# Four stages between the passes over edges of a graph network, put into one block each, by groups of seven node rows

## The chip, the cores and the metric

The kernel runs on one core of one Trainium2 chip. The core has five engines with queues of their own: TensorE (PE; its weight loads are shown as PEld), VectorE (DVE), ScalarE (ACT), GpSimd (POOL) and SyncE (SP). The metric is device microseconds of one execution. A time shown for a kernel is the median of several executions.

## What is computed

A graph of 6250 nodes with 64 features each and 200000 edges, sorted by destination, goes through four layers. Each adds its input and takes a layer norm:

```python
def _layernorm(x, eps=1e-05):
    m = mean(x); v = var(x)
    return (x - m) / sqrt(v + eps)

x = _layernorm(x + spline(x, ...))     # two spline convolutions, mean over destinations
x = _layernorm(x + attention(x, ...))  # below
x = _layernorm(x + gcn(x, ...))
x = _layernorm(x + softmax_attention(x, ...))

# attention: sums, means and maxima of weighted edge features, by source and by destination
cat = concatenate((out, opinion, inn, inn_opinion), axis=1)   # agg3 = mean*aw[0] + max*aw[1] + sum*aw[2]
return cat @ weight + bias
# gcn: three convolutions, then one product
x2 = relu(gcn_conv(x, w1, ...)); x3 = relu(gcn_conv(x2, w2, ...)); x4 = relu(gcn_conv(x3, w3, ...))
return concatenate([x, x4], axis=1) @ lw + lb
# softmax attention over the edges of a destination
z = x @ Wn; e = edge_attr @ We
score = leaky_relu((z @ att_src)[src] + (z @ att_dst)[dst] + e @ att_edge)
alpha = softmax of score over the edges of dst
return segment_sum((z[src] + e) * alpha, dst) + x
```

## The kernel before

**Layout.** Nodes lie in 128 partitions of 49 rows each. Edges lie in 128 chunks of 1568. A pass over edges (`spline_pass` twice, `attention_pass`, `source_pass`, `graph_pass` three times, `softmax_pass`) gathers rows of a table by GpSimd, step by step, and leaves running sums in memory. Behind each pass `complete_and_fetch` (line 245) joins the chunks' sums and lets GpSimd gather the 49 rows per node back, one gather for each row number. Its argument `beside` puts further work into the same block. With `groups` there is one semaphore for each seven gathers, so that work can start on a group of seven node rows when those have come.

**Blocks.** The program is a sequence of blocks. All engines meet at the end of a block. Within one, each engine has its own stream, and semaphores order them. `on_vector` adds a list of VectorE operations to a block, and `Chain`/`step` counts them.

**Products of node rows.** `dense` (line 84) treats 49 rows in seven groups of seven. For a group, ScalarE copies the input to `xin` (line 170), TensorE transposes it to `tp` in PSUM (line 207), VectorE copies that to `xt` (line 125), TensorE multiplies by the weights into `acc` (line 216), and VectorE adds a bias or another tile (line 133) or, without bias, ScalarE saves `acc` (line 177). Without `prepare` ScalarE copies one group ahead, and a product in a block of its own has two `acc` buffers where PSUM allows it. With `prepare` VectorE first makes the group's input, and its order is

```python
for i in range(GROUPS):
    prepare(dve, step, i, slice(i * G, (i + 1) * G))
    copy_out(i, i % 2)
    if i:
        add_bias(i - 1, (i - 1) % 2)
add_bias(GROUPS - 1, 0)
```

while TensorE's order is always turn(0), then turn(i+1), multiply(i). ScalarE's order with `prepare` is copy(0), then copy(i+1), save(i).

**Layer norm.** `layer_norm` (lines 403 to 437) runs eight VectorE operations, with one square root on ScalarE before the last two, over all 49 rows at once, or by groups when it has a `prepare`.

**The four places that the change touches.**
- *Beside the gathers behind the second spline pass* (lines 1996 to 2006): keys of the wide classes by VectorE, their turning by `turn_keys` (line 749: transposes on TensorE eight blocks of keys at a time, copies by ScalarE, one store by SP), then the layer norm by groups.
- *The sources' stage* behind the source pass (lines 2148 to 2169 and the first product behind it): beside the gathers VectorE combines the destinations' sums, multiplies them (`w_dst`), adds the layer's input, makes the keys of the class (`class_keys`, ten operations) and turns them. Then, in blocks of their own: `combine` of the sources' sums (lines 2099 to 2103), the product of the two inputs with `w_src` and `w_lab`, the layer norm, the product with `w1` of 16 columns. Then line 2201 begins the GCN's first table.
- *The GCN's end* (lines 2206 to 2270): beside the gathers behind the third convolution the product of `xs` with `lws[0]` and the one with `w3` (`prepare=own_part`). Then in blocks of their own relu of `x4` (line 2198), the product with `lws[1]`, the layer norm, two small products for the edge attention (`p_edge_att`), and a block with the product with `wns` (table of the softmax pass, stored by group), `split_wide` (VectorE splits the table into three parts in bfloat16, lines 740 to 742) and `spread_to_edges` (GpSimd scatters 49 rows of it, line 1009, each seven behind one saved group, then gathers `first_rows`, line 1013).
- *The very end*: beside the last gathers a product with `prepare`; then the layer norm, and `finish`, which stores the output by three DMAs.

Of the kernel before, what the change touches and what calls it, by code (L numbers as in the profile page):

```python
# [17 lines left out]
F32 = mybir.dt.float32  # L18
BF16 = mybir.dt.bfloat16
# [27 lines left out]
GROUP_SLOTS = 7  # L47
ON_CHIP = {16: 8, 32: 6}
# [34 lines left out]
def dense(nc, sig, xs, weights, out, width, store=None, bias=None, block=None, scope=None, prepare=None, ready=0):  # L83
# [7 lines left out]
    with ExitStack() as ctx:  # L91
# [8 lines left out]
        xin = [sb(f"xin{k}_", [P, G, d]) for k, d in enumerate(k_dims)]  # L100
        xt = [sb(f"xt{k}_", [d, G, P]) for k, d in enumerate(k_dims)]
        tp = [ctx.enter_context(nc.psum_tensor(f"tp{uid}_{k}", [P, 8, P], F32)) for k in range(K)]
        slot = next(s for s in (64, 128, 256) if width <= s)
        ACCS = 2 if 2 * K + slot // 32 <= 8 and block is None else 1
        acc = [ctx.enter_context(nc.psum_tensor(f"acc{uid}_{b}", [P, 8, slot], F32)) for b in range(ACCS)]
# [13 lines left out]
        def _(dve):  # L119
            def copy_out(i, b):  # L120
                dve.wait_ge(turned.sem, turned.base + i + 1)

                dve.wait_ge(product.sem, product.base + i - 1)
                for k in range(K):
                    ins = nc.vector.tensor_copy(flat(xt[k][b][:]), flat(tp[k][0:k_dims[k], 0:G, :]))
                ins.then_inc(turned_sb.sem, 1)
# [8 lines left out]
            if prepare:  # L135
                step = Chain(dve, dve_s.sem, dve_base)
                for i in range(GROUPS):
                    prepare(dve, step, i, slice(i * G, (i + 1) * G))
                    prepared[0] = (step.n - dve_base) // (i + 1)
                    copy_out(i, i % 2)  # L140
                    if i:
                        add_bias(i - 1, (i - 1) % 2)
# [5 lines left out]
            copy_out(0, 0)  # L148
# [10 lines left out]
        def _(act):  # L159
# [3 lines left out]
            def copy(i, b):  # L163

                act.wait_ge(turned.sem, turned.base + i - 1)
# [13 lines left out]
            if prepare:  # L179
                copy(0, 0)  # L180
# [6 lines left out]
            copy(0, 0)  # L187
# [558 lines left out]
def turn_keys(nc, sig, block, scope, key, keys):  # L746
# [5 lines left out]
    ps = scope.enter_context(nc.psum_tensor(f"p_keys{uid}", [P, 8, P], F32))  # L752
    pe_s, act_s, dve_s, moved = (sig[n] for n in ("pe_step", "act_step", "dve_step", "moved"))
    rounds = [range(k, min(k + 8, KEY_BLOCKS)) for k in range(0, KEY_BLOCKS, 8)]
# [16 lines left out]
    def _(act):  # L771

        nc.scalar.activation(turned[:, KEY_BLOCKS - 1, :], sig["ident"][:], ACT.Copy, scale=0.0).then_inc(act_s.sem, 1)
        for n, blocks in enumerate(rounds):
# [3 lines left out]
            ins = nc.scalar.activation(turned[:, whole[0]:whole[-1] + 1, :], ps[:, 0:len(whole), :], ACT.Copy)  # L778
# [969 lines left out]
def gnn(nc, out, x, src, dst, u, ew, labels, label_rows, attrs, spline1, root1, bias01, spline2, root2, bias02,  # L1748
# [3 lines left out]
    with ExitStack() as ctx:  # L1752
# [193 lines left out]
        with ExitStack() as tmp:  # L1946
# [6 lines left out]
            for k in range(2):  # L1953
# [7 lines left out]
                with ExitStack() as fetch:  # L1961
# [15 lines left out]
                    def beside(block, scope):  # L1977
# [13 lines left out]
                        else:  # L1991
# [12 lines left out]

                            on_vector(nc, sig, wide_keys, block)
                            turn_keys(nc, sig, block, scope, wide_key, wide_key_rows)
                            layer_norm(nc, sig, y, xs, block, scope, mean_and_own)
# [3 lines left out]
        src_key = rank  # L2011

# [6 lines left out]


        with ExitStack() as tmp:
# [3 lines left out]
            with ExitStack() as rows:  # L2025
                t1 = sb("t1", [P, J, 2 * C + 1], F32, rows)

                with ExitStack() as c2:
                    ps = c2.enter_context(nc.psum_tensor("p_label_att", [P, 512], F32))
                    block = c2.enter_context(nc.Block())  # L2030
                    act_s, pe_s, dve_s = sig["act_step"], sig["pe_step"], sig["dve_step"]

                    TABLE, SHIFTED, DEGREES, MASKED = dve_s.base + 4, dve_s.base + 6, dve_s.base + 9, dve_s.base + 11
# [9 lines left out]
                    def _(pe):  # L2043
# [4 lines left out]
                        nc.tensor.matmul(ps[0:2 * LABELS, C:2 * C], twt[:, LABELS:3 * LABELS], w_ef[:, 1, :], start=False, stop=True).then_inc(pe_s.sem, 1)  # L2048

                    @block.vector  # L2050
                    def _(dve):
# [15 lines left out]
                        assert step.n == DEGREES  # L2067
                        step(V.tensor_copy(tw_rows[:], repeat(twt[:, 0:LABELS], B)))
# [16 lines left out]
                        step(V.tensor_tensor(dinv[:], dinv[:], some[:], ALU.mult))  # L2085
                        dve_s.base = step.n

                    act_s.base += 2
                    pe_s.base += 2
# [55 lines left out]
            with ExitStack() as rows:  # L2145
                agg_src = sb("agg_src", [P, J, RUN], F32, rows)

                def of_destinations(block, scope):
                    combine(agg_dst, 1, LABELS, 0, r_dst, comb_dst, block)
                    dense(nc, sig, [comb_dst], [w_dst[:]], y, C, bias=b1[:], block=block, scope=scope, ready=sig["dve_step"].base)  # L2150
# [3 lines left out]
                def class_keys(step):  # L2154

                    in_class = flat(agg_dst[:])[:, 0:T]
                    step(V.tensor_copy(src_key[:, 0:T], src_lo[:, 0:T]))
                    for q in range(CLASSES - 1, 0, -1):
                        step(V.tensor_scalar(in_class, src_hi[:, 0:T], q * CLASS - 0.5, None, ALU.is_gt))
                        step(V.scalar_tensor_tensor(src_key[:, 0:T], in_class, float(P * q), src_key[:, 0:T], ALU.mult, ALU.add))  # L2160
                        step(V.scalar_tensor_tensor(src_hi[:, 0:T], in_class, -float(CLASS * q), src_hi[:, 0:T], ALU.mult, ALU.add))

                complete_and_fetch(nc, sig, (link_s, step_pen_s, use_pen_s), final, SUMS, RUN, fix_src, running_src, end_src, agg_src,
                                   beside=of_destinations)
                comb_src = agg_dst[:, :, 0:2 * C]
# [6 lines left out]

        with ExitStack() as tmp:
            widths = (16, 16, 32)
            t = [sb(f"gt{k}", [P, J, c], F32, tmp) for k, c in enumerate(widths)]
            agg = [sb(f"gagg{k}", [P, J, c], F32, tmp) for k, c in enumerate(widths)]
            x2, x3, x4 = sb("x2", [P, J, 16], F32, tmp), sb("x3", [P, J, 32], F32, tmp), sb("x4", [P, J, C], F32, tmp)
# [40 lines left out]
            convolve(0, lambda step: scaled(step, t[0], x2, 16), lambda block, _, own_part: on_groups(nc, sig, own_part, block))  # L2218
            convolve(1, second_table, lambda block, scope, own_part: dense(nc, sig, [agg[1]], [w2[:]], x3, 32, bias=gb[1][:], block=block, scope=scope, prepare=own_part))
            convolve(2, third_table, after_third)  # L2220
# [3 lines left out]
        if stop == 2:  # L2224
            return finish()


        with ExitStack() as tmp:
            t3 = sb("t3", [P, J, C + 2], F32, tmp)
            first_rows = sb("first_rows3", [P, C + 2], F32, tmp)  # L2230
            at_dst, begun = sb("at_dst", [P, T + 2 * B], F32, tmp), sb("begun3", [P, T], F32, tmp)
# [118 lines left out]
```

## Time and profile before

| what | value |
|---|---|
| median of three executions | 18977.52 us (18898.96 to 19062.78) |
| profiled execution, its own time | 18985.57 us |
| span of the profiled execution | 18983.8 us |
| granted TensorE clock, mean | 0.653 of full speed |
| busy: PE, DVE, ACT, POOL | 47%, 49%, 14%, 57% of the span |

The span is what the hardware profiler records of one execution, from its first instruction to its last; the execution's own time includes what lies around it. Shares of busy time are means over the whole; what a change in one stage is worth has to be read from the windows and the timeline of that stage.

### The profile page before, as it was taken

To read this page: it belongs to the slowest core of one execution; us is meant where nothing else is said; L and a number is where in the kernel's file an instruction comes from. 1 tells how busy PE (TensorE), PEld (TensorE's weight loads), DVE (VectorE), ACT (ScalarE), POOL (GpSimd) and SP (SyncE) were. 2 spreads that over 40 slices of the span, in tenths; PEclk is the share of its full clock that TensorE was granted. 3 is DMA by queue.
4 is the path that set the end of the run, shared out by engine and by line. 5 is a ranking of instruction groups with operands and counts; after the bars stand their busy time and mean duration, and the time that the engine had idled before them with its cause. 6 is when DMAs were issued, how large, how long until landed. Compare 5 with 4: busy or idle time off the path is not lost. (4 is left out here: it accounts for less than half of the span.)

```text
span 18983.8 us, 188390 instructions
## 1 busy us (share of the span) xinstructions
PE 8934.0 (47%) x54366; PEld 6001.8 (32%) x54366; DVE 9246.0 (49%) x20892; ACT 2657.9 (14%) x6925; POOL 10731.7 (57%) x10524
## 2 busy tenths in 40 slices
PE   4444444444420000000002547776776777678886
PEld 3333333333310000000000136665664333434333
DVE  4455533333334444444445954544544555466665
ACT  1222212222200000000001310000000111012221
POOL 5666656566556666666664015555554555366665
PEclk9555555555555555555555658887887888689897
DMA  2222212222222222222224731111111111022221
GB/s 71 63 63 62 63 54 79 81 81 80 80 63 78 82 88 78 83 83 88 81 80 143 273 115 30 31 31 28 30 31 27 32 33 32 21 55 62 61 60 51
DMA packets 631954, 1295.15 MB, mean 68 GB/s; under 512 B 219506, under 2 KB 366135, under 8 KB 606403
## 3 DMA queue, kind: packets, MB, share of 16 engines
q1 hardware_dynamic: 279776, 776.44, 11.8%
q0 software_dynamic: 337792, 456.35, 10.3%
q10 hardware_dynamic: 14337, 61.82, 0.9%
q8 instruction: 17, 0.28, 0.0%
q14 instruction: 32, 0.25, 0.0%
HBM read 623.75 MB, written 671.67 MB: 68 GB/s over the span
## 5 line engine op out<-in xcount | busy, mean ns | idle before, releaser
L520 POOL DMA_INDIRECT rows<-spline_table,index x3136 | 3231.9, 1031 | 1960.6 <-ACT index L538 1000.5
L907 PE MATMUL p_slots<-part,one_lo 128*128 128x208 bf16 (+1 forms) x25872 | 3666.7, 301 | 1234.7 <-issue 1081.1
L867 POOL DMA_INDIRECT rows<-gcn_table,index x2548 | 2516.2, 988 | 2510.2 <-DVE msg L985 1495.8
L907 PEld LDWEIGHTS p_slots<-part,one_lo 128*128 128x128 bf16 x25872 | 2571.8, 106 | 2329.1 <-issue 1635.9
L1103 POOL DMA_INDIRECT sent<-a_msg,a_place x1568 | 1583.8, 1010 | 1094.6 <-DVE a_run L1218 608.8
L1157 PE MATMUL a_p_score<-tw_att,a_label 128*128 128x16 f32 x196 | 59.0, 381 | 4279.5 <-DMA a_label<-in_labels 2019.1
L1513 PE MATMUL e_p_slots<-soft_part,e_one_lo 128*128 128x455 bf16 x8232 | 1782.3, 376 | 155.8 <-issue 154.1
L954 DVE TENSOR_TENSOR picked<-p_slots,one_hi 128x832 f32<-128x832 f32 (+1 forms) x588 | 686.9, 1168 | 2351.3 <-remote 1929.2
L1471 POOL DMA_INDIRECT e_rows<-soft_table,e_index x1176 | 1373.1, 1168 | 754.1 <-DVE e_msg L1624 401.9
L1095 POOL DMA_INDIRECT a_rows<-att_table,a_index x1568 | 1518.2, 968 | 484.8 <-issue 473.9
L625 PE MATMUL p_look<-seen,lo_tf 128*128 128x49 f32 x3136 | 907.2, 424 | 1186.2 <-ACT earlier L546 819.0
L1157 PEld LDWEIGHTS a_p_score<-tw_att,a_label 128*128 128x128 f32 x196 | 49.3, 311 | 4424.0 <-issue 3685.1
L695 DVE TENSOR_TENSOR picked<-p_look,one_hi 128x392 f32<-128x392 f32 x196 | 111.1, 567 | 2577.9 <-PE p_look L627 2036.5
L625 PEld LDWEIGHTS p_look<-seen,lo_tf 128*128 128x128 f32 x3136 | 802.5, 321 | 1249.6 <-ACT earlier L546 864.2
L1513 PEld LDWEIGHTS e_p_slots<-soft_part,e_one_lo 128*128 128x128 bf16 x8232 | 834.2, 102 | 1073.0 <-issue 403.2
L1187 DVE SCALAR_TENSOR_TENSOR a_xdst<-a_xdst,a_keep,a_begun 128x64 f32<-128x64 f32 x1568 | 448.1, 286 | 1146.2 <-DVE a_xdst L1187 543.5
L683 DVE SCALAR_TENSOR_TENSOR run<-run,keep,msg 128x65 f32<-128x65 f32 (+1 forms) x3136 | 895.9, 286 | 111.9
L607 PE MATMUL p_same<-lo_t 128*128 128x128 bf16 x1568 | 477.8, 305 | 890.9 <-issue 460.8
L1222 DVE SCALAR_TENSOR_TENSOR a_run<-a_run,a_pen,a_msg 128x128 f32<-128x128 f32 x1568 | 543.3, 346 | 595.8 <-DVE a_run L1218 405.4
L895 ACT ACTIVATE run_rows<-run 128x256 f32<-128x256 f32 (+1 forms) x294 | 230.1, 783 | 4239.2 <-DVE run L989 4101.3
L1218 DVE SCALAR_TENSOR_TENSOR a_run<-a_run,a_keep,a_msg 128x72 f32<-128x72 f32 x1568 | 455.4, 290 | 671.8 <-DVE a_run L1222 355.3
L546 ACT ACTIVATE earlier<-p_same 128x1280 bf16<-128x1280 f32 x392 | 484.9, 1237 | 1792.5 <-remote 1448.0
(425 smaller groups left out, 15674.8 us busy)
## 6 DMA issues: line engine op xcount, KB each, us to landing
running_dst<-a_run SPq DMA_DIRECT2D x98, 1600.0 KB
running_src<-s_run SPq DMA_DIRECT2D x98, 1600.0 KB
running<-e_run_rows SPq DMA_DIRECT2D x98, 656.0 KB
s_rows<-sent ACTq DMA_DIRECT2D x98, 584.0 KB
keys<-key_rows SPq DMA_DIRECT2D x200, 256.0 KB
running<-run SPq DMA_DIRECT2D x98, 520.0 KB
rows<-spline_table,index POOLq DMA_INDIRECT x3136
running<-run SPq DMA_DIRECT2D x98, 512.0 KB
```

The costliest lines, as they stand in the source:

```text
L520: pool.indirect_dma_start(out=rows[h][:, k, :], out_offset=None, in_=table, in_offset=offsets(index[h][:, k:k + 1])).then_inc(gathered[h], 16)
L546: nc.scalar.activation(flat(earlier[q % 2][:]), flat(p_same[:, 0:PAIRS, :]), ACT.Relu).then_inc(same_sb, 1)
L625: nc.tensor.matmul(p_look[:, kk, 0:J], lo_tf[q % 2][:, k, :], seen[q % 2][:], start=True, stop=False)
L683: step(nc.vector.scalar_tensor_tensor(run[h][:, k, :], before, keep[h][:, k:k + 1], msg[h][:, k, :], ALU.mult, ALU.add))
L867: pool.indirect_dma_start(out=rows[h][:, K + k, :], out_offset=None, in_=table, in_offset=offsets(index[h][:, k:k + 1])).then_inc(gathered ...
L907: ins = nc.tensor.matmul(to, one_lo[h][:, q, e:e + P], flat(part[:, q, :, :]), start=q == 0 and part_no == 0, stop=q == CLASSES - 1 and pa ...
L954: step(nc.vector.tensor_tensor(picked[g][:], slots(g), mask, ALU.mult))
L1095: pool.indirect_dma_start(out=rows[h][:, k, :], out_offset=None, in_=table, in_offset=offsets(index[h][:, k:k + 1])).then_inc(gathered[h], 16)
L1103: pool.indirect_dma_start(out=sent, out_offset=offsets(place[h][:, k:k + 1]), in_=msg[h][:, k, 0:SENT], in_offset=None).then_inc(scattered ...
L1222: step(nc.vector.scalar_tensor_tensor(run[h][:, k, SUMS:RUN], before[:, SUMS:RUN], pen[h][:, k:k + 1], msg[h][:, k, IN0:WIDE], ALU.add, AL ...
L1471: pool.indirect_dma_start(out=rows[h][:, K + k, :], out_offset=None, in_=table, in_offset=offsets(index[h][:, k:k + 1])).then_inc(gathered ...
L1513: ins = nc.tensor.matmul(p_slots[g][:, k, 0:Z * WIDE_CLASS], one_lo[h][:, q, e:e + P], flat(part[:, q, :, :]), start=q == 0 and part_no == ...
```

## The change

- A class `Norm` does the layer norm by groups in a block that exists already: six VectorE operations for each of the seven groups, a square root per group on ScalarE, and, as `group`, the last two operations of a group, which serve as `prepare` of the product that follows.
- A class `Bench` holds one set of `xin`, `xt`, `tp` and `acc` for all products of a block. The first copies of each product there wait for the whole product before it (`freed`).
- `class_keys` and the turning of its keys move from the sources' stage to the place behind the turning of the wide keys. `turn_keys` works on four blocks of keys at a time.
- The two edge attention products and their three VectorE copies move to the block that prepares the attention pass.
- The sources' stage becomes one block: the combination runs by groups as `prepare` of the product with two inputs, as soon as a group has come; `Norm` and the 16-column product follow in it.
- The GCN's end becomes one block: relu by groups is the `prepare` of the product with `lws[1]`; `Norm`, the product with `wns`, the split and the scatters follow in it. Tiles of the GCN are laid out anew for that.
- The last norm runs in the block of the last gathers, and SP stores the output by groups, two DMAs each, three for the first four groups.

The diff, cut to these parts:

```diff
+class Norm:
+    def __init__(self, nc, sig, block, scope, y, out, sq=None):
...
+            for cut in cuts:
+                step(nc.vector.tensor_reduce(s[:, cut], y[:, cut, :], AX.X, ALU.add))
+                step(nc.vector.tensor_scalar(s[:, cut], s[:, cut], 1.0 / C, None, ALU.mult))
+                step(nc.vector.tensor_tensor(y[:, cut, :], y[:, cut, :], spread(s[:, cut], C), ALU.subtract))
+                step(nc.vector.tensor_tensor(sq[:], y[:, cut, :], y[:, cut, :], ALU.mult))
+                step(nc.vector.tensor_reduce(s[:, cut], sq[:], AX.X, ALU.add))
+                step(nc.vector.tensor_scalar(s[:, cut], s[:, cut], 1.0 / C, 1e-5, ALU.mult, ALU.add))
+                variances.append(step.n)
...
+            for cut, made in zip(cuts, variances):
+                act.wait_ge(dve_s.sem, made)
+                nc.scalar.activation(self.std[:, cut], s[:, cut], ACT.Sqrt).then_inc(act_s.sem, 1)
...
+    def group(self, dve, step, g, cut):
+        dve.wait_ge(self.act_s.sem, self.made + g + 1)
+        step(self.nc.vector.reciprocal(self.s[:, cut], self.std[:, cut]))
+        step(self.nc.vector.tensor_tensor(self.out[:, cut, :], self.y[:, cut, :], spread(self.s[:, cut], C), ALU.mult))
...
+        def freed(base, i):
+            return base if bench and i is FIRST else base + i - 1
...
-                dve.wait_ge(product.sem, product.base + i - 1)
+                dve.wait_ge(product.sem, freed(product.base, i))
...
-                act.wait_ge(turned.sem, turned.base + i - 1)
+                act.wait_ge(turned.sem, freed(turned.base, i))
...
+    AT_ONCE = 4
...
+                            def class_keys(step):
+                                step(V.tensor_copy(src_key[:], src_lo[:, 0:T]))
+                                for q in range(CLASSES - 1, 0, -1):
+                                    step(V.tensor_scalar(in_class[:], src_hi[:, 0:T], q * CLASS - 0.5, None, ALU.is_gt))
+                                    step(V.scalar_tensor_tensor(src_key[:], in_class[:], float(P * q), src_key[:], ALU.mult, ALU.add))
+                                    step(V.scalar_tensor_tensor(src_hi[:, 0:T], in_class[:], -float(CLASS * q), src_hi[:, 0:T], ALU.mult, ALU.add))
                             on_vector(nc, sig, wide_keys, block)
                             turn_keys(nc, sig, block, scope, wide_key, wide_key_rows)
+                            on_vector(nc, sig, class_keys, block)
+                            turn_keys(nc, sig, block, scope, src_key, key_rows)
                             layer_norm(nc, sig, y, xs, block, scope, mean_and_own)
...
-                    on_vector(nc, sig, lambda step: (step(V.tensor_tensor(y[:], y[:], xs[:], ALU.add)), class_keys(step)), block)
-                    turn_keys(nc, sig, block, scope, src_key, key_rows)
...
+                    def combined(dve, step, g, cut):
+                        dve.wait_ge(groups[g].sem, groups[g].base)
+                        step(V.tensor_tensor(comb_src[:, cut, 0:C], agg_src[:, cut, LABELS:LABELS + C], spread(share[:, cut], C), ALU.mult))
+                        step(V.scalar_tensor_tensor(comb_src[:, cut, 0:C], agg_src[:, cut, SUMS:SUMS + C], mix[:, 1:2], comb_src[:, cut, 0:C], ALU.mult, ALU.add))
+                        step(V.tensor_scalar(comb_src[:, cut, C:2 * C], agg_src[:, cut, SUMS + C:RUN], mix[:, 1:2], None, ALU.mult))
+                        step(V.tensor_tensor(comb_lab[:, cut, 0:LABELS], agg_src[:, cut, 0:LABELS], spread(share[:, cut], LABELS), ALU.mult))
+                    dense(nc, sig, [comb_src, comb_lab], [w_src[:], w_lab[:]], y, C, bias=y, block=block, scope=scope, prepare=combined, bench=bench)
+                    norm = Norm(nc, sig, block, scope, y, xs, spare[:, 4096:4096 + GROUP_SLOTS * C].rearrange("p (g c) -> p g c", g=GROUP_SLOTS))
+                    dense(nc, sig, [xs], [w1[:]], x2, 16, block=block, scope=scope, prepare=norm.group, bench=bench)
...
-                combine(agg_src, 0, LABELS, 0, r_src, comb_src)
-            dense(nc, sig, [comb_src, comb_lab], [w_src[:], w_lab[:]], y, C, bias=y)
-            layer_norm(nc, sig, y, xs)
...
             def after_third(block, scope, own_part):
-                dense(nc, sig, [xs], [lws[0][:]], y, C, bias=lbs[:], block=block, scope=scope)
-                dense(nc, sig, [agg[2]], [w3[:]], x4, C, bias=gb[2][:], block=block, scope=scope, prepare=own_part)
-            dense(nc, sig, [xs], [w1[:]], x2, 16)
+                dense(nc, sig, [xs], [lws[0][:]], y, C, bias=lbs[:], block=block, scope=scope, bench=bench)
+                dense(nc, sig, [agg[2]], [w3[:]], x4, C, bias=gb[2][:], block=block, scope=scope, prepare=own_part, bench=bench)
+                dense(nc, sig, [x4], [lws[1][:]], y, C, bias=y, block=block, scope=scope, bench=bench,
+                      prepare=lambda dve, step, g, cut: step(V.tensor_scalar(x4[:, cut, :], x4[:, cut, :], 0.0, None, ALU.max)))
+                norm = Norm(nc, sig, block, scope, y, xs)
+                dense(nc, sig, [xs], [wns[:]], t3, C + 2, nodes(soft_table), block=block, scope=scope, bench=bench, wide=wide,
+                      prepare=norm.group)
...
+                on_vector(nc, sig, lambda step: split_wide(nc, t3[:, :, 0:C + 1], rest, parts, step), block)
+                spread_to_edges(nc, sig, block, t3[:, :, C + 1:C + 2], first_at, begun_s, soft_table, first_dst[:], first_rows3, saved)
...
-            on_vector(nc, sig, lambda step: relu(step, x4))
-            dense(nc, sig, [x4], [lws[1][:]], y, C, bias=y)
-            layer_norm(nc, sig, y, xs)
...
                 dense(nc, sig, [attr_sum], [wes[:]], y, C, bias=y, block=block, scope=scope, prepare=normalised)
+                norm = Norm(nc, sig, block, scope, y, xs)
...
+                    for g, n in enumerate(made):
+                        j0, j1 = g * GROUP_SLOTS, (g + 1) * GROUP_SLOTS
+                        sp.wait_ge(dve_s.sem, n)
+                        for p, q in ((0, EVEN), (EVEN, LAST)):
+                            sp.dma_start(out[p * J:q * J, :].rearrange("(p j) c -> p j c", j=J)[:, j0:j1, :], xs[p:q, j0:j1, :]).then_inc(moved.sem, 16)
...
-            layer_norm(nc, sig, y, xs)
-        finish()
```

## Rows read from the trace of the kernel before

**Rows 1.** The page's first line.
```profile
span 18983.8 us, 188390 instructions
```

**Rows 2.** Windows of the four stretches: from:to, length, each engine's busy us, PEclk, DMA share, GB/s.
```profile
5319.00:5464.00 145.00, 38.47 (x164) 32.29 (x164) 54.27 (x96) 8.64 (x19) 48.24 (x51) 0.50 0.08 17
11095.00:11375.00 280.00, 141.98 (x605) 120.34 (x605) 104.70 (x94) 23.42 (x41) 53.79 (x52) 0.52 0.08 22
16393.00:16697.00 304.00, 136.84 (x594) 115.24 (x594) 101.98 (x86) 18.70 (x41) 107.86 (x101) 0.50 0.05 11
18842.00:18984.00 142.00, 36.14 (x153) 28.27 (x153) 48.34 (x66) 4.19 (x11) 49.55 (x51) 0.50 0.11 27
```

**Rows 3.** Window of the product with two inputs.
```profile
11234.00:11310.00 76.00, 71.40 (x294) 57.55 (x294) 18.91 (x21) 7.84 (x14) 0.00 (x0) 0.59 0.00 0
```

**Rows 4.** Timeline behind the second spline pass, VectorE: start, us, operation, count, idle before and releaser.
```profile
5429.65 0.20 DVE L429 RECIPROCAL lnsum<-lnstd 128x7 f32<-128x7 f32 x1 [2.32 <-ACT lnstd L437]
...
5454.10 0.62 DVE L420 TENSOR_REDUCE lnsum<-y 128x7 f32<-128x448 f32 x1
...
5457.45 0.20 DVE L429 RECIPROCAL lnsum<-lnstd 128x7 f32<-128x7 f32 x1 [0.34 <-ACT lnstd L437]
```

**Rows 5.** Timeline of the sources' stage, several engines.
```profile
11199.83 0.98 DVE L2157 CAST rank<-src_lo 128x1568 f32<-128x1568 bf16 x1
...
11213.01 1.79 DVE L2161 SCALAR_TENSOR_TENSOR src_hi<-agg_dst,src_hi 128x1568 bf16<-128x1568 f32 x1
...
11223.87 0.31 DVE L2099 TENSOR_SCALAR share<-r_src,mix 128x49 f32<-128x49 f32 x1 [9.07 <-PEq L250]
...
11234.18 0.95 ACT L170 ACTIVATE xin<-agg_dst 128x896 f32<-128x896 f32 x1 [14.14 <-PEq L1710]
...
11262.14 0.53 PE L216 MATMUL acc<-w_src,xt 128*128 128x64 f32 x2
...
11270.61 3.25 PE L207 MATMUL tp<-ident,xin 128*128 128x128 f32 x14
...
11309.16 0.62 DVE L133 TENSOR_TENSOR y<-acc,y 128x448 f32<-128x448 f32 x1 [7.88 <-PE acc L216]
...
11329.35 1.04 ACT L170 ACTIVATE xin<-xs 128x448 f32<-128x448 f32 x2 [4.52 <-PEq L403]
...
11365.00 0.97 DVE L2201 TENSOR_TENSOR gt<-x,dinv 128x784 f32<-128x784 f32 x1 [5.48 <-PEq L91]
```

**Rows 6.** Timeline of two products with a prepare: saves without bias, biases with one.
```profile
2692.63 0.92 ACT L177 ACTIVATE d<-acc 128x896 f32 x1 [5.24 <-PE acc L216]
...
2699.36 0.92 ACT L177 ACTIVATE d<-acc 128x896 f32 x1 [5.34 <-PE acc L216]
...
16493.07 0.62 DVE L133 TENSOR_TENSOR x<-acc,gb 128x448 f32<-128x448 f32 x1 [1.65 <-PE acc L216]
...
16499.95 0.62 DVE L133 TENSOR_TENSOR x<-acc,gb 128x448 f32<-128x448 f32 x1 [2.04 <-PE acc L216]
```

**Rows 7.** Timeline of the GCN's end, several engines.
```profile
16532.86 1.79 DVE L2198 TENSOR_SCALAR x<-x 128x3136 f32<-128x3136 f32 x1 [0.54 <-PEq L250]
...
16570.72 0.62 DVE L133 TENSOR_TENSOR y<-acc,y 128x448 f32<-128x448 f32 x1 [2.23 <-PE acc L216]
...
16592.77 1.04 ACT L170 ACTIVATE xin<-xs 128x448 f32<-128x448 f32 x2 [6.38 <-PEq L2233]
...
16602.85 1.01 POOL L1009 DMA_INDIRECT begun_s<-t,first_at  x1 [142.20 <-ACT t L177]
...
16632.59 0.56 ACT L177 ACTIVATE t<-acc 128x462 f32 x1 [18.67 <-remote]
...
16659.53 6.63 POOL L1009 DMA_INDIRECT begun_s<-t,first_at  x1 [0.30 <-issue]
...
16687.59 0.34 SPq L1742 DMA_DIRECT2D begun<-begun_s  x1
```

**Rows 8.** Timeline of the very end, the output's stores.
```profile
18976.43 2.03 SPq L1742 DMA_DIRECT2D out<-xs  x3
```

More of the change, by code:

```diff
@@ L47 @@
 GROUP_SLOTS = 7
+FIRST = 0
 ON_CHIP = {16: 8, 32: 6}
@@ new lines, with __init__, sb, take @@
+class Bench:
+    def __init__(self, nc, scope, dims, more=()):
+        uid = nc.next_id()
+        G = GROUP_SLOTS
+        def sb(name, k, shape):
+            return [scope.enter_context(nc.sbuf_tensor(f"{name}{uid}_{k}_{b}", shape, F32)) for b in range(2)]
+        self.tp = [scope.enter_context(nc.psum_tensor(f"tp{uid}_{k}", [P, 8, P], F32)) for k in range(len(dims) + len(more))]
+        self.acc = scope.enter_context(nc.psum_tensor(f"acc{uid}", [P, 8, C], F32))
+        self.xin = [sb("xin", k, [P, G, d]) for k, d in enumerate(dims)] + [m[0] for m in more]
+        self.xt = [sb("xt", k, [d, G, P]) for k, d in enumerate(dims)] + [m[1] for m in more]
+    def take(self, dims):
+        return ([[t[:, :, 0:d] for t in pair] for pair, d in zip(self.xin, dims)], [[t[0:d, :, :] for t in pair] for pair, d in zip(self.xt, dims)])
@@ L89, in dense @@
+def dense(nc, sig, xs, weights, out, width, store=None, bias=None, block=None, scope=None, prepare=None, ready=0, bench=None, wide=None):
     G = GROUP_SLOTS
@@ L186, in _ @@
                 return
-            copy(0, 0)
+            copy(FIRST, 0)
             copy(1, 1)
@@ L2163, in gnn @@
[L2163 to L2168 removed]
+                    dense(nc, sig, [comb_dst], [w_dst[:]], y, C, bias=b1[:], block=block, scope=scope, ready=sig["dve_step"].base, bench=bench)
@@ L2177, in gnn, with narrow @@
-            x2, x3, x4 = sb("x2", [P, J, 16], F32, tmp), sb("x3", [P, J, 32], F32, tmp), sb("x4", [P, J, C], F32, tmp)
+            small = sb("gcn_small", [P, J * 96], F32, tmp)
+            small_at = iter(range(0, J * 96, J * 16))
+            def narrow(c):
+                at = [next(small_at) for _ in range(c // 16)][0]
+                return small[:, at:at + J * c].rearrange("p (j c) -> p j c", c=c)
+            t = [narrow(16), narrow(16), sb("gt2", [P, J, 32], F32, tmp)]
+            agg = [narrow(16), narrow(16), sb("gagg2", [P, J, 32], F32, tmp)]
@@ L2178, in convolve @@
+            x3 = narrow(32)
+            t3 = small[:, 0:J * (C + 2)].rearrange("p (j c) -> p j c", c=C + 2)
             def convolve(k, make, beside):
@@ L2294, in after, with last, _ @@
                 dense(nc, sig, [attr_sum], [wes[:]], y, C, bias=y, block=block, scope=scope, prepare=normalised)
+                norm = Norm(nc, sig, block, scope, y, xs)
+                made, moved, dve_s = [], sig["moved"], sig["dve_step"]
+                def last(step):
+                    for g in range(J // GROUP_SLOTS):
+                        norm.group(nc.vector, step, g, slice(g * GROUP_SLOTS, (g + 1) * GROUP_SLOTS))
+                        made.append(step.n)
+                on_vector(nc, sig, last, block)
+                @block.sync
+                def _(sp):
+                    sent = 0
+                    for g, n in enumerate(made):
[3 more added lines that the diff above has]
+                            sp.dma_start(out[p * J:q * J, :].rearrange("(p j) c -> p j c", j=J)[:, j0:j1, :], xs[p:q, j0:j1, :]).then_inc(moved.sem, 16)
+                            sent += 1
+                        if j0 < REST:
+                            k = min(j1, REST)
+                            sp.dma_start(out[LAST * J + j0:LAST * J + k, :].unsqueeze(0), xs[LAST:LAST + 1, j0:k, :]).then_inc(moved.sem, 16)
+                            sent += 1
+                    sp.wait_ge(moved.sem, moved.base + 16 * sent)
+                    moved.base += 16 * sent
             twice = sb("twice", [P, J, C], F32, tmp)
             complete_softmax(nc, sig, link, final, fix_dst, running[C + 2 + EDIM], end_dst, agg, groups, after)
-            layer_norm(nc, sig, y, xs)
-        finish()
 def kernel(**inputs):
```

125 lines of the change are left out of this document (67 added, 58 removed).

## The prediction

> **What bounds the kernel now.** I read three views. The page first: one execution spans 18983.8 us [rows 1] and lies 1.8 us inside its own time of 18985.57 us. Second the windows of the four stretches that the diff rewrites: 145, 280, 304 and 142 us, 871 together, 4.6% of the span [rows 2]; the other 18113 us hold the passes over edges, which the diff leaves as they are. So a change that rearranges work within the four moves the whole by far less than 4.6%. Read [rows 2] column by column: no engine is busy for much over half of any stretch, so what sets them is a chain of handovers, and not one engine's work. The third view, the timeline, tells which chain in each:
>
> - Beside the spline's second gather VectorE sets the end: the layer norm by groups stands behind the keys on it, and its long wait is 2.32 us for ScalarE's first square root [rows 4].
> - In the sources' stage the steps stand one behind the other: keys of the class, their turning and the block's end, the combination, a product of two inputs, a norm, a product of 16 columns [rows 5]. The product of two inputs is TensorE's own: 71.40 of 76 us busy [rows 3].
> - At the end of the GCN relu, product, norm, product and then GpSimd's 49 scatters follow each other, and the scatters end the stage [rows 7].
> - At the very end stand the norm and three stores [rows 8].
>
> **What decides the sum: a product with a `prepare`.** Without one, ScalarE copies a group ahead and TensorE hardly pauses: the two-input product spends 8.47 us on a group's 14 pairs of products (11262.14 to 11270.61) and 3.0 on its transposes (their row has 3.25, its end overlapping the next), a period of 11.5 us [rows 5]. With `prepare`, VectorE's order is prepare(i), copy_out(i), bias(i-1). Bias(i-1) waits for products(i-1); behind it on VectorE stands prepare(i+1), for that waits ScalarE's copy(i+1), for the copy the transposes(i+1), and behind those in TensorE's queue stand products(i). So the steps are serial. The trace has this form twice: 6.88 us a group with a bias (16493.07 to 16499.95), and 6.73 without (2692.63 to 2699.36), where ScalarE's save(i) stands ahead of its copy(i+2) [rows 6]. An unprepared product of about that size takes 35.65 us for seven groups with its start (11329.35 to 11365.00), 5.1 each [rows 5]. The change gives four products a `prepare` that had none. That is its price; what it buys is that preparations and block ends leave the path.
>
> **The change, part by part.**
>
> *Keys moved to the spline's stage.* The ten operations last from 11199.83 to 11214.80, 15.0 us [rows 5]. In the new place VectorE sets the end, so they count whole. The second turning puts its copies on ScalarE ahead of the first root, so the wait of 2.32 us [rows 4] grows by about 1. Its DMA goes by SP's queue behind that of the first keys; that and its transposes on TensorE lie beside the norm's 40 us on VectorE and cost nothing there; without the norm they would be the 9 us that now lie between the keys and the combination [rows 5]. **+16** (15 to 20).
>
> *Sources' stage.* Removed: keys, turning and block end, 11199.83 to 11223.87, 24.0 us, and the combination to 11234.18, 10.3: -34.3 [rows 5]. Added:
> - Two-input product with `prepare`: of the 10.3 us, 9.4 are the four operations for all rows, 1.34 a group. Seven small operations cost more than a whole one, as the norm below shows, so I take 1.8. The period is 11.5 + bias 0.6 + prepare 1.8 + ScalarE's two copies 1.2 (0.95 for the first) + handovers 0.5 = 15.6. First products begin about 8 us after the start; six periods, the last products and their bias follow: about 112 us, where 11234.18 to 11309.78 was 75.6 [rows 5]: +36.4. The granted clock there is 0.59 and not 0.50 as nearly everywhere in these stretches [rows 2, 3], so TensorE ran at 2.4 GHz for 0.18 of the 76 us, 14 us, which would be 28 at 1.2 GHz. If such stretches go on, 14 us go: +22.
> - The norm by groups: six operations from 5454.10 to 5457.11, 3.0 us a group [rows 4], 21.2 for seven, against 19.6 from 11309.78 to 11329.35 [rows 5]: +1.6. The roots are long ready when the multiplies want them.
> - The 16-column product with `prepare`: 6.73 less the shorter save (0.3 for 0.92), 6.1 a group; with its start 46.3 against 35.65 [rows 5, 6]: +10.7.
> - The share, 0.31. The edge attention goes to a block of the attention's own, beside its scatters, and costs nothing there; without that cover it would be its present 1.9 (below).
>
> -34.3 + 36.4 + 1.6 + 10.7 + 0.3 = **+15** (-10 to +18; the lower end is the faster clock with a prepare that TensorE hides).
>
> *End of the GCN.* Relu by groups, 0.4 each, replaces 1.79 and two block ends [rows 7]. The product gets the serial period of [rows 6]: 6.9, 48.3 for seven, from 16532.5 to 16581, where it ended at 16571.34 [rows 7]. The norm takes 21.3, to 16602.3. Before, 16571.34 to 16592.77 was 21.4: the norm's 19.6 and 1.9 for the edge attention. Then a first multiply 0.9, the 10.1 us that lie between the first copy and the first scatter (16592.77 to 16602.85), and a second multiply and its handover ahead of the first save, 1.9: first scatter at 16615.2, 12.3 later than now [rows 7]. From there GpSimd sets the end; with its pace kept the block ends at about 16700 in place of 16687.5: **+13**. Below: a scatter of 6.63 us, where others take 1.01, stands blocked while VectorE splits the table [rows 7]; were none left by then, +7. Above: products' signals come late while GpSimd issues. ScalarE's save at 16632.59 waited 18.67 us so [rows 7], and with `prepare` the copy after next stands behind that save; were each group to take 12 instead of 6.4 us, the products and not the scatters set the end, +33. I take +13, as the scatters' pace is the row at hand.
>
> The Trainium skill, "SBUF — State Buffer", section "Who interferes with whom", says that a VectorE instruction with two inputs in SBUF and a GpSimd instruction that reads SBUF exclude each other. The row of 6.63 us agrees, and by the rule such scatters wait again wherever the split meets them; the sum stays at +13.
>
> *The very end.* The norm's six operations 21.2 and seven reciprocals with multiplies at 0.88, 6.2, make 27.4 us where 19.6 was. Stores go out by group, so only the last group's two lie behind; from 18976.43 three whole ones took 7.4 to the span's end, 2.03 of it issuing [rows 8]; I take 3.5 for two of a seventh, between nothing and 7.4. 27.4 + 3.5 - 19.6 - 7.4 = **+4** (0 to 8).
>
> Sum: 16 + 15 + 13 + 4 = **+48 us**, bounds 12 to 79. On its own time that is 19033.6; the profiled execution lies 8 us above the median of 18977.52, so against the median the forecast is **19025**.
>
> **Rivals.**
>
> *The products keep their pace (faster).* If bias, prepare and copy run beside TensorE's products after all, the two-input product stays at 75.6 and the small ones at 36. Then the sources' stage gains 34.3 - 1.6 - 0.3 = 32.4; the GCN's end gains 3 (relu, block ends and the edge attention's 1.9, less the norm's 1.7); with +16 and +4 that is 15 less: 18962. The sign turns in the two-input product, if the small ones keep their pace: 75.6 over seven groups is 10.8, and 15 us more over seven bring it to 12.9 a group; under that the kernel is faster. [rows 6] speak against it, the same code having run serially there. Chance 0.12.
>
> *Late signals under the scatters.* The GCN's end costs +33: in all +68, 19045. The 18.67 us of [rows 7] speak for it; against it that GpSimd now begins later, with more groups ready. Chance 0.22.
>
> *The clock.* If the two-input product keeps its 14 us at 2.4 GHz, it is 14 us shorter: +34, 19011. [rows 3] leave it open, since the one product in which TensorE hardly pauses is the one with the higher clock. "TensorE: Matmul & The Clock Gate" of the Trainium skill, section "HAM oscillation — how this bites in real kernels", says that gaps between products bring the clock down; by it the serial form loses these stretches, and the sum above stands. Chance of the shorter form 0.16.
>
> *The passes move.* Code and tiles of the 18113 us outside lie elsewhere now. Three runs of one kernel lay from 18898.96 to 19062.78; a shift of 1% is 180 us and would bury all the above. No row speaks for a sign. Chance 0.08, half each way.
>
> **How the numbers follow.** The forecast as worked out has 0.42, the mechanisms 0.12, 0.22 and 0.16, the shift 0.08. About 1% (190 us) is what a measurement of this kernel can tell from no change. All but the shift lie between -15 and +79, so within it: same 0.92, faster and slower 0.04 each. The range takes 18962 to 19045 and adds on either side what a median of few runs may be off, 30 to 65 us by the three shown: 18930 to 19110.
>
> **What would show it.** In the sources' stage the distance of `acc` from group to group in the two-input product: 15.6 as forecast, 11.5 for the rival. The 16-column product at 6 us a group. In the spline's stage the next block at about 5480. At the GCN's end the first scatter 83 us after the third product's last bias, and ScalarE's waits named "remote" between scatters. Changed periods in the passes' lines would make all of this beside the point.

## The result and the profile after

| what | before | changed |
|---|---|---|
| median, 42 executions each | 18999.39 us | 19050.71 us |
| ratio changed / before | | 1.0023 (95% interval 1.0014 to 1.0033) |
| span of the profiled execution | 18983.8 us | 19046.9 us |

By the ratio the change makes the kernel 0.23% slower, 44 us on 18999 (27 to 63 by the interval); the two medians themselves lie 51 us apart. That is less than the 1% within which the forecast expected it, and it is told from zero only because there were 42 executions of each. The forecast was +48 us. Its 19025 us stood on a median of three executions, 18977.52; the median of 42 is 22 us higher, and so the changed kernel's 19050.71 is 26 us above the 19025.

Where the time went is read from stages: the same pair of instructions is looked up in each profile. "Spline's stage" runs from the first gather behind the second spline pass to the first operation of the attention's preparation; "sources' stage" from the sum of `y` and `xs` to the first GCN table; "GCN's end" from the last own part to the scan of `at_dst`; "very end" from the last `y<-y,twice`, the preparation of the last group, to the end.

| stage, us | before | changed | difference | forecast |
|---|---|---|---|---|
| spline's stage | 138.8 | 154.7 | +15.9 | +16 |
| preparation of the attention | 73.2 | 73.1 | 0 | 0 |
| sources' stage | 168.6 | 174.6 | +5.9 | +15 |
| GCN's end | 170.7 | 190.1 | +19.4 | +13 |
| very end | 37.7 | 42.7 | +5.0 | +4 |
| sum | | | +46.3 | +48 |

The two profiled spans differ by 63.1 us, so 16.8 of it lies in the passes between. Stretches of those differ by -25 to +37 us; of that, more below, at e7.

The windows of the changed kernel, first the four stretches that answer to [rows 2], then two periods of the product with two inputs (from:to, length, each engine's busy us, PEclk, DMA share, GB/s):

```profile
5302.00:5463.00 161.00, 42.65 (x177) 34.30 (x177) 68.92 (x106) 11.19 (x25) 48.17 (x51) 0.50 0.08 18
11092.00:11378.00 286.00, 139.39 (x592) 118.04 (x592) 101.13 (x155) 22.97 (x43) 53.66 (x52) 0.52 0.07 20
16394.50:16718.00 323.50, 136.49 (x590) 114.59 (x590) 109.06 (x137) 20.34 (x49) 101.92 (x101) 0.50 0.04 11
18900.00:19046.90 146.90, 36.15 (x153) 28.31 (x153) 56.01 (x114) 5.40 (x17) 49.09 (x51) 0.50 0.11 26
...
11219.70:11233.00 13.30, 9.21 (x42) 7.47 (x42) 4.60 (x8) 1.14 (x2) 0.00 (x0) 0.63 0.00 0
11246.30:11262.00 15.70, 11.56 (x42) 9.34 (x42) 4.65 (x9) 1.14 (x2) 0.00 (x0) 0.50 0.00 0
```

Over the four windows together TensorE is busy for about as long as before, 354.7 us against 353.4, and VectorE for 335.1 against 309.3. So the stretches grew by waits and by VectorE's work in smaller pieces, which e4 prices for the norms. The last two lines show the same 42 products and transposes in 13.3 us at a granted clock of 0.63 and in 15.7 us at 0.50.

The timeline of the changed kernel, in the order of the stages (start, us, engine, line, operation, idle time before and releaser):

```profile
5420.86 0.62 DVE L2041 TENSOR_TENSOR y<-agg,r_dst 128x448 f32<-128x448 f32 x1 [0.23 <-DVE src_hi L2084]
...
5428.41 0.20 DVE L498 RECIPROCAL lnsum<-lnstd 128x7 f32<-128x7 f32 x1 [3.23 <-ACT lnstd L506]
...
11193.12 3.42 DVE L2250 TENSOR_TENSOR y<-y,xs 128x3136 f32<-128x3136 f32 x1 [0.22 <-DVE y L202]
...
11232.40 0.62 DVE L202 TENSOR_TENSOR y<-acc,y 128x448 f32<-128x448 f32 x1 [3.86 <-PE acc L285]
...
11245.74 0.62 DVE L202 TENSOR_TENSOR y<-acc,y 128x448 f32<-128x448 f32 x1 [3.78 <-PE acc L285]
...
11261.40 0.62 DVE L202 TENSOR_TENSOR y<-acc,y 128x448 f32<-128x448 f32 x1 [6.20 <-PE acc L285]
...
11299.99 0.63 DVE L202 TENSOR_TENSOR y<-acc,y 128x448 f32<-128x448 f32 x1 [8.86 <-PE acc L285]
11300.84 0.62 DVE L101 TENSOR_REDUCE nsum<-y 128x7 f32<-128x448 f32 x1 [0.23 <-DVE y L202]
...
11322.30 0.20 DVE L121 RECIPROCAL nsum<-nstd 128x7 f32<-128x7 f32 x1 [0.23 <-DVE nsum L106]
...
11367.68 0.97 DVE L2313 TENSOR_TENSOR gcn_small<-x,dinv 128x784 f32<-128x784 f32 x1 [6.21 <-PEq L319]
...
16615.37 0.56 ACT L246 ACTIVATE gcn_small<-acc_soft 128x462 f32 x1 [5.24 <-PE acc_soft L285]
...
16616.79 1.01 POOL L1080 DMA_INDIRECT begun_s<-gcn_small,first_at  x1 [154.86 <-ACT gcn_small L246]
...
16634.53 3.25 PE L285 MATMUL acc_soft<-wns,xt 64*128 64x66 f32 x14
...
16646.60 0.56 ACT L246 ACTIVATE gcn_small<-acc_soft 128x462 f32 x1 [13.82 <-remote]
...
16677.62 0.56 ACT L246 ACTIVATE gcn_small<-acc_soft 128x462 f32<-128x462 f32 x1 [15.50 <-remote]
16678.41 6.09 DVE L809 CAST soft_part<-gcn_small 128x3185 bf16<-128x3185 f32 x1 [21.44 <-ACT gcn_small L246]
...
16693.01 0.99 POOL L1084 DMA_INDIRECT first_rows<-soft_table,first_dst  x1 [0.30 <-issue]
...
16702.23 5.74 DVE L809 CAST soft_part<-soft_rest 128x3185 bf16<-128x3185 f32 x1
16713.30 3.48 DVE L2360 TENSOR_TENSOR_SCAN at_dst<-keep,first_rows,begun 128x1568 f32<-128x1568 f32 x1
...
19036.60 0.20 DVE L121 RECIPROCAL nsum<-nstd 128x7 f32<-128x7 f32 x1 [0.23 <-DVE nsum L106]
...
19042.03 2.58 SPq L2397 DMA_DIRECT2D out<-xs  x6
```

Read it from above. In the spline's stage the keys end just before 5420.86, and the wait for the first root is 3.23 us where [rows 4] have 2.32. In the sources' stage the product's last bias now begins at 11299.99, 103.5 us after the end of the sum of `y` and `xs` (11193.12 + 3.42); before, it was 109.3 us from the keys' start at 11199.83 to 11309.16, with keys and combination in between [rows 5]. So of the keys' 24 us and the combination's 10 that are gone, the product has eaten all but 6. The biases follow each other by 13.3 us (11232.40 to 11245.74) or 15.7 (to 11261.40), where the prediction read 11.5 from [rows 5]; the kernel before had 9.1 and 11.5 in turn, as shown at e1. The norm takes 21.5 us, the product of 16 columns 45.4. At the GCN's end products that ran from 16634.53 to 16637.8 are saved only at 16646.60; the last save is at 16677.62, 62 us after the first. So VectorE's split begins late and ends at 16708, 5.3 us before the scan of `at_dst`, while GpSimd had issued its last transfer at 16693. At the very end SP issues the last six stores from 19042.03, and the span ends 2.3 us after it is done with that.

### The profile page after: what moved, and what is told of

Read it like the earlier page. It is cut to its first block and busy times, and to the rows that moved or that the text cites. A ratio compares the mean times of both kernels' runs of the same rounds, so it can differ in the third digit from the quotient of the medians.

```text
span 19046.9 us, 188481 instructions
## 1 busy us (share of the span) xinstructions
PE 8940.5 (47%) x54366; PEld 6010.0 (32%) x54366; DVE 9270.6 (49%) x21066; ACT 2663.1 (14%) x6945; POOL 10714.3 (56%) x10524
```

## The experiments

The kernels e1 to e4 ran once each, on another chip than e5 to e7; the kernel before took 19330.74 us in its one execution there. Their whole times say nothing beside those above, but stages compare: on both chips those that an edit doesn't touch agree within 0.5 us, except the product with two inputs, whose period has two values. Some expectations count the spline's stage from the first operation on the wide keys, 64.4 us in the changed kernel; the table counts it from the first gather.

| stage, us | before | changed | e1 | e2 | e3 | e4 | e5 | e6 | e7 |
|---|---|---|---|---|---|---|---|---|---|
| spline's stage | 138.8 | 154.7 | 155.1 | 139.6 | 154.7 | 154.8 | 130.1 | 154.8 | 154.8 |
| attention's preparation | 73.2 | 73.1 | 73.1 | 79.4 | 73.1 | 73.2 | 82.0 | 73.1 | 73.1 |
| sources' stage | 168.6 | 174.6 | 142.8 | 172.0 | 176.9 | 172.4 | 133.6 | 144.4 | 176.9 |
| GCN: first to last own part (the `prepare` of the product with `w3`) | 38.9 | 38.9 | 38.9 | 38.9 | 38.9 | 38.9 | 24.2 | 38.9 | 38.9 |
| GCN's end | 170.7 | 190.1 | 174.2 | 190.3 | 217.4 | 183.3 | 170.1 | 175.2 | 190.1 |
| very end | 37.7 | 42.7 | 42.7 | 42.7 | 42.7 | 35.8 | 35.8 | 42.7 | 42.7 |

**e1: prepare one group ahead.** The theory: what the change pays is the serial order of a prepared product. The rival: the clock, or VectorE's own work.

```diff
+                if ahead:
+                    make(0)
                 for i in range(GROUPS):
-                    prepare(dve, step, i, slice(i * G, (i + 1) * G))
...
+                    make(i + 1 if ahead else i)
                     copy_out(i if i else FIRST, i % 2)
                     if i:
...
-            if prepare:
+            if prepare and not ahead:
```

`make(i)` calls `prepare` for group i. The last two lines let ScalarE copy a group ahead, as in a product without `prepare`.

> The changed kernel, with one thing different: in the four products that got a prepare, VectorE prepares a group one earlier (prepare(i+2) stands ahead of copy_out(i+1) and of bias(i)), and ScalarE copies a group ahead, as it does without prepare. Nothing is added or taken away. If the serial order is what the prepared products cost, the two-input product goes from 103 us to about 80, the 16-column product from 45 to 38, the product with lws[1] from 48.5 to 38, the sources' stage (from the sum of y and xs to the first GCN table) from 174.6 to 140-150, the GCN's end (from the last own part to the scan of at_dst) from 190 to 172-180. If instead TensorE's clock or VectorE's own work sets the period, the three products keep their times within 3 us.

Sources' stage 142.8 us, GCN's end 174.2. The timeline's biases of the two-input product in e1:

```profile
11348.45 0.62 DVE L202 TENSOR_TENSOR y<-acc,y 128x448 f32<-128x448 f32 x1 [3.54 <-PE acc L291]
11359.96 0.62 DVE L202 TENSOR_TENSOR y<-acc,y 128x448 f32<-128x448 f32 x1 [6.20 <-PE acc L291]
11369.13 0.62 DVE L202 TENSOR_TENSOR y<-acc,y 128x448 f32<-128x448 f32 x1 [3.86 <-PE acc L291]
11380.64 0.62 DVE L202 TENSOR_TENSOR y<-acc,y 128x448 f32<-128x448 f32 x1 [6.20 <-PE acc L291]
...
11410.74 0.62 DVE L202 TENSOR_TENSOR y<-acc,y 128x448 f32<-128x448 f32 x1 [8.86 <-PE acc L291]
```

The periods are 11.51 and 9.17 us in turn, those of the unprepared product in the kernel before:

```profile
11250.24 0.62 DVE L133 TENSOR_TENSOR y<-acc,y 128x448 f32 x1 [3.90 <-PE acc L216]
11259.33 0.62 DVE L133 TENSOR_TENSOR y<-acc,y 128x448 f32 x1 [3.96 <-PE acc L216]
11270.84 0.62 DVE L133 TENSOR_TENSOR y<-acc,y 128x448 f32 x1 [6.30 <-PE acc L216]
```

From the sum of `y` and `xs` to the last bias it is 83.2 us against 106.9, and from the first reciprocal to the GCN's table 37.3 against 45.4. The same instructions, moved by one group, give back 32 us in one stage and 16 in the other: the order is the price. VectorE's order and ScalarE's were changed together; which of them would do was not told apart.

**e2: the keys one block later.** GpSimd scatters in the attention's preparation for some 60 us while VectorE stands idle.

```diff
-                            on_vector(nc, sig, class_keys, block)
-                            turn_keys(nc, sig, block, scope, src_key, key_rows)
                             layer_norm(nc, sig, y, xs, block, scope, mean_and_own)
...
+                    on_vector(nc, sig, class_keys, block)
                     spread_to_edges(nc, sig, block, xs, first_at, begun_x, att_table, first_dst[:], first_rows)
+                    turn_keys(nc, sig, block, c2, src_key, key_rows)
```

> The changed kernel, with the keys of the class and their turning put one block later: into the preparation of the attention pass, where VectorE stands idle for 60 us while GpSimd scatters. If the 16 us of the spline's stage are these operations standing on the path, that stage goes from 64.4 to 48-50 us and the preparation block keeps its 73 us. The rival: VectorE's operations with two inputs and GpSimd's scatters shut each other out, so the preparation block grows by up to the six operations of 1.79 us, 11 us, and most of the gain is lost.

The spline's stage is 139.6 us, 15.1 less, and the preparation 79.4, 6.3 more. The gain comes as expected, and so does the rival's price, though it takes less than half of the gain. The timeline of e2 in that block:

```profile
5521.55 0.97 POOL L1080 DMA_INDIRECT begun_x<-xs,first_at  x1 [0.31 <-issue]
...
5529.86 1.79 DVE L2179 SCALAR_TENSOR_TENSOR src_key<-class_of,src_key 128x1568 f32<-128x1568 f32 x1
5530.26 2.24 POOL L1080 DMA_INDIRECT begun_x<-xs,first_at  x1 [0.30 <-issue]
...
5534.52 1.79 DVE L2179 SCALAR_TENSOR_TENSOR src_key<-class_of,src_key 128x1568 f32<-128x1568 f32 x1
5534.91 2.25 POOL L1080 DMA_INDIRECT begun_x<-xs,first_at  x1 [0.30 <-issue]
```

A scatter beside none of the keys' operations takes 0.97 us, those beside them 1.43 to 2.25. There are eight of these, together 14.03 us, and 8 x 0.97 = 7.76 would have done: 6.3 us, the whole growth. Two inputs are not needed for this: in e5, where the wide keys lie there too, a scatter takes 1.71 us beside operations with one input; the first with two begins 0.08 us before its end:

```profile
5456.72 0.98 DVE L2171 TENSOR_SCALAR in_class<-in_class 128x1568 f32<-128x1568 f32 x1
5457.12 1.71 POOL L1086 DMA_INDIRECT begun_x<-xs,first_at  x1 [0.30 <-issue]
5457.74 0.98 DVE L2172 TENSOR_SCALAR in_class<-in_class 128x1568 f32<-128x1568 f32 x1
5458.75 1.79 DVE L2173 SCALAR_TENSOR_TENSOR wide_slot<-in_class,src_hi 128x1568 bf16<-128x1568 f32 x1
```


**e3: scatters held until the last save.**

```diff
-                if saved and j % 7 == 0:
-                    pool.wait_ge(sig["saved"].sem, saved + j // 7 + 1)
+                if saved and j == 0:
+                    pool.wait_ge(sig["saved"].sem, saved + 7)
```

> The changed kernel, with the 49 scatters at the GCN's end held until the last of the seven groups is saved, so that GpSimd issues nothing while the product with wns runs. If products' signals come late because GpSimd issues, the waits of 9 to 15 us between saves vanish, the saves come every 6.2 us, the last of them about 38 us after the first (now 62.3 us), VectorE's split begins some 25 us earlier, and the scatters end the stage: about 63 us for them and two blocked ones of 6 us, some 20 us later than now in all. If the late signals have another cause (stores, the code's loop), the saves keep their distances, 62 us from first to last.

ScalarE's saves in the timeline of e3, then VectorE and GpSimd behind the last of them:

```profile
16942.42 0.56 ACT L246 ACTIVATE gcn_small<-acc_soft 128x462 f32 x1 [5.24 <-PE acc_soft L285]
...
16948.57 0.56 ACT L246 ACTIVATE gcn_small<-acc_soft 128x462 f32 x1 [5.13 <-PE acc_soft L285]
...
16977.54 0.56 ACT L246 ACTIVATE gcn_small<-acc_soft 128x462 f32<-128x462 f32 x1 [3.40 <-PE acc_soft L285]
16978.32 6.09 DVE L809 CAST soft_part<-gcn_small 128x3185 bf16<-128x3185 f32 x1 [6.88 <-ACT gcn_small L246]
...
16984.44 6.11 DVE L811 TENSOR_TENSOR soft_rest<-gcn_small,soft_part 128x3185 f32<-128x3185 f32 x1
16985.40 5.95 POOL L1080 DMA_INDIRECT begun_s<-gcn_small,first_at  x1 [0.30 <-issue]
```

The saves come every 6.15 or 6.36 us, the last 3.96 after the one before it; none waits for a "remote" releaser, and the last is 35.1 us after the first instead of 62.3. So the late signals are there when GpSimd issues and gone when it doesn't; the stores by group are still there, so they are not the cause. The stage is nevertheless 27 us longer (217.4), as the scatters now start 35 us later and there are 49 of them: the disturbance costs less than giving up the overlap. By which way GpSimd's transfers delay TensorE's signals was not tried.

**e4: the norm's first part over all rows.**

```diff
-        s, cuts = self.s, [slice(g, g + GROUP_SLOTS) for g in range(0, J, GROUP_SLOTS)]
+        s, cuts = self.s, [slice(0, J)]
...
-        dve.wait_ge(self.act_s.sem, self.made + g + 1)
+        dve.wait_ge(self.act_s.sem, self.made + 1)
```

> The changed kernel, with the first six operations of the three norms over all 49 rows at once instead of seven groups; the reciprocal and multiply stay by groups. If the groups' small operations cost what the sum says, each norm's first part goes from 21.4 us to 14.5, with about 1.5 us for a root that now has to be waited for: the sources' stage, the GCN's end and the very end become 5 us shorter each. The rival, that operations cost by their elements alone, gives no change at all.

The first and the last row of that part in the timeline of e4, in the sources' stage:

```profile
11455.25 3.42 DVE L101 TENSOR_REDUCE nsum<-y 128x49 f32<-128x3136 f32 x1 [0.23 <-DVE y L202]
...
11469.80 0.20 DVE L121 RECIPROCAL nsum<-nstd 128x7 f32<-128x7 f32 x1 [0.31 <-ACT nstd L114]
```

14.6 us in place of 21.5. The root costs 0.31 us of waiting and not 1.5, so the GCN's end and the very end gain 6.8 and 6.9 us, more than the 5 expected. The sources' stage gains 2.2 net: its product had three periods of 15.7 us in this execution, where the first profile of the changed kernel had two, and its first bias came 2.4 us later. The very end is 1.9 us shorter than before the change.

**e5: all of it together.** e1's order also for the product with `w3`, e4's norm, and both sets of keys (wide and class) as in e2.

> The changed kernel with all that the first runs point to: products prepared one group ahead (the four of the change and the one with w3), the first part of each norm over all rows, and both sets of keys with their turning in the preparation of the attention pass. By the stages: the spline's stage 64.4 to about 43 us, the preparation block 73 to 82 (more scatters shut out), the sources' stage 174.6 to 136, the GCN's end 190 to 167 and the product with w3 some 10 less, the very end 42.7 to 35.8. Against the kernel before that is 40 to 50 us less, a ratio of 0.9975; against the changed kernel some 90 less. If the gains are given back in the passes, the ratio stays at 1.

Median 18991.9 us of 12 executions against 19044.53 of 23 of the kernel before on the same chip: ratio 0.9970 (0.9953 to 0.9987), so 0.3% faster than the kernel before. With the changed kernel, whose own ratio is 1.0023, it was not measured side by side. The stages sum up to -8.7 + 8.8 - 35.0 - 14.7 - 0.6 - 1.9 = -52 us, which is 0.9973. Nothing is seen to be given back in the passes, within the interval's 32 us to either side. The GCN's end came 3 us longer than expected, and the product with `w3` gave 14.7 us where some 10 were expected.

**e6: e1 again, timed.**

> The changed kernel with the four products prepared one group ahead, a second time and timed. Its stages in the first run sum up to +0 us against the kernel before (spline's stage +16, sources -26, GCN's end +4, very end +5), so a ratio of 1.000; if the passes take part, it lies off that by more than 0.002. The periods of the two-input product are 9.1 to 11.5 us again.

Ratio 0.9993 (0.9974 to 1.0012), not told apart from the kernel before. Its stages sum up to +1 us. The periods are 11.5 and 9.1 to 9.2 us again.

**e7: the changed kernel again.**

> The changed kernel unaltered, a second profile. The stages between the passes come out within 3 us of the first (the two-input product's periods are 15.7 us, or 13.3 where TensorE's clock rises in them), while the passes over edges differ by tens of us either way, as they did between the kernel before and the changed one.

All stages but one agree with the first profile within 0.1 us; the sources' stage is 2.3 longer, with periods of 13.3, 13.3, 13.2, 15.8 and 15.7 us and a first bias that comes 2.4 us later. Between the stages, the stretch from the second GCN table to the third differs by 10 us and that of the softmax pass by 21, in one and the same kernel. So the 16.8 us of the first comparison that lie in the passes are no more than what one kernel shows from execution to execution, and nothing lays them to the change.

## Why the prediction came right, step by step

- *The frame.* Only the four stretches move, and the whole moves by their sum: 46.3 us by stages, 44 by the ratio, 48 forecast. The rival of passes shifted by 1% is out: e5, e6 and the changed kernel all have ratios that their stages explain within the intervals.
- *Spline's stage.* +15.9 for +16: 15.0 of keys and 0.9 more of waiting for the root.
- *Sources' stage.* The step that failed in size is the period of the two-input product. 15.6 was worked out from its parts, and the periods at 0.50 are 15.7 us. But three of the first five are 13.3, as TensorE was granted 2.4 GHz for a part of each. That is some 7 of the 9 us by which the product, at 103 us, came out shorter than 112. Two more terms were off and nearly cancelled. The first products began 15.5 us after the start and not 8, as TensorE turns group 1 ahead of multiplying group 0 and so waits for a second preparation. And there are five periods and not six: between the sixth and the last products no group is left to be turned, so the last began only 7.0 us after the sixth. The norm (21.5 for 21.2) and 16-column product (45.4 for 46.3) came as summed. The clock's rival, held at 0.16 and 14 us shorter, is what happened in this term, by half.
- *GCN's end.* The first scatter came 83 us after the third product's last bias, as forecast. The step that failed is "from there GpSimd sets the end". The rival of late signals set it, at 10.4 us from save to save (62.3 over six) where the rival's 12 was too much: the split began at 16678 and the block ended with it. +19.4 lies between +13 and +33. e3 shows the cause by taking it away. GpSimd kept its pace, 76.2 us from its first scatter to its last transfer against 77.7 before, but it no longer ended the stage.
- *Very end.* +5.0 for +4. 4.1 us lie between the last multiply and the end, for the 3.5 taken: SP is still issuing stores, up to 19044.6.
- *Products keep their pace*, the rival of the other sign, needed a period under 12.9 us. With the change's order no run had a full period below 13.2, with e1's they are 9.1 to 11.5, and then the kernel is level with the one before (+1 us by stages).

Two errors of size, -9 and +6, cancelled in the sum. That the sum came out within 2 us of the stages is luck; it was better than its terms.

The page "SBUF — State Buffer" of the Trainium skill, section "Who interferes with whom", was cited for the blocked scatters. e3 agrees in detail: 5.95 us beside the operation with two inputs, none of the five beside the cast over 1.01. In the changed kernel only one scatter was left to be blocked (6.06 us); the kernel before had two, of which [rows 7] show the first. The rows of e5 above show scatters stretched beside operations with one input as well.

The page "TensorE: Matmul & The Clock Gate" of the Trainium skill, section "HAM oscillation — how this bites in real kernels", says that gaps between products bring the clock down. Here the measurement decides against the step drawn from it: TensorE stood idle for 4.1 of 13.3 us in a period and was granted 0.63 in it. What decides between 13.3 and 15.7 us from period to period is open; e2, with the same code in that stage, had 13.3 in all of its first five.

## What to carry to other kernels

A merged block removes a barrier, but work put on the path of a software pipeline (groups that overlap, each a step behind the next) as a `prepare` costs its whole latency per group unless it is issued a group ahead; count the period of the longest cycle of waits before and after, not the barriers. Moving work to "where an engine is idle" pays only if that engine doesn't end the new stage too: the class keys cost 15 us in a stage that VectorE ends, and 6 in one that GpSimd ends (e2). And small operations have a price of their own: the same six operations over 49 rows took 14.6 us at once and 21.5 in seven groups.

## What the runs showed of the hardware that was not expected

TensorE's signals arrive late while GpSimd issues scatters: products done at about 16637.8 were saved at 16646.60, and with GpSimd silent the same handover has no such wait (e3). VectorE's keys, all below 1.8 us, stretched a scatter of 0.97 us to as much as 2.25 (e2), and operations with one input stretched one to 1.71 (e5), while the casts of the split stretched none beyond 1.01 (e3). And the mean granted clock of one and the same kernel lay between 0.643 and 0.788 over its executions, with median times of 19048 us below 0.7 and 19057 above: no effect of TensorE's clock on the whole time is seen.
